# Causal attention in a three-stage transformer block: 64-row operands for two heads at a time, and a ring of three banks for the row maxima

**Trace summary.** One profiled execution on the slowest core, in us unless ns is written; L12 is line 12 of the kernel. 1 busy time (PEld: TensorE's weight loads), 2 busy tenths in 40 slices (PEclk: granted clock), 3 DMA queues, 4 the chain that ended last, 5 costly groups with the idle time before them and its releaser, 6 DMA issues. The chain is left out here.

```text
span 4629.4 us, 82419 instructions
## 1 busy us (share of the span) xinstructions
PE 3999.4 (86%) x26720; PEld 2776.4 (60%) x26720; DVE 3020.2 (65%) x6604; ACT 2325.8 (50%) x4681; POOL 1254.3 (27%) x1029
## 2 busy tenths in 40 slices
PE   5999898899999578888888888887999898999897
PEld 4888776788767333333333333325888676888775
DVE  3888744788744476675665766716888545888644
ACT  2666543566644114555455455563666543666532
POOL 2666400666500100000000000004666202666300
PEclk8999999999999858999999999998999998999998
DMA  3000100000000100000000000001000100000002
GB/s 128 1 0 0 44 0 13 1 0 0 0 7 0 39 2 2 2 3 3 3 3 3 3 3 2 3 37 50 1 0 0 44 0 13 1 0 0 7 0 73
DMA packets 43484, 56.96 MB, mean 12 GB/s; under 512 B 20016, under 2 KB 35200, under 8 KB 42496
## 3 DMA queue, kind: packets, MB, share of 16 engines
q1 hardware_dynamic: 43264, 54.16, 3.4%
HBM read 39.98 MB, written 12.59 MB: 11 GB/s over the span
## 5 line engine op out<-in xcount | busy, mean ns | idle before, releaser
L659 PE MATMUL banks<-arena 128*32 128x512 f32 (+14 forms) x5504 | 1131.1, 465 | 177.6 <-DVE arena L1621 108.7
L1621 DVE TENSOR_REDUCE arena<-banks 128x1 f32<-128x512 f32 (+3 forms) x1280 | 721.3, 606 | 203.6 <-PE banks L659 189.5
L659 PEld LDWEIGHTS banks<-arena 128*32 128x32 f32 (+3 forms) x5504 | 352.9, 111 | 825.7 <-DVE arena L1621 471.3
L1293 ACT ACTIVATE arena<-banks 128x1024 f32<-128x1024 f32 (+3 forms) x640 | 561.1, 895 | 463.7 <-PE banks L659 459.2
L1156 ACT ACTIVATE local_space<-local_space 128x256 f32<-128x256 f32 x1024 | 506.3, 496 | 399.0 <-DVE local_space L1443 399.0
L659 PE MATMUL banks<-local_space 64*128 64x256 f32 (+1 forms) x6144 | 505.6, 316 | 3.5 <-DVE local_space L1414 3.5
L1734 POOL TENSOR_TENSOR local_space<-local_space 128x1024 f32<-128x1024 f32 x128 | 302.0, 2359 | 623.9 <-DVE local_space L1391 623.9
L659 PEld LDWEIGHTS banks<-local_space 64*128 64x128 f32 (+1 forms) x6144 | 413.2, 155 | 65.7 <-issue 46.6
L1736 POOL TENSOR_TENSOR local_space<-local_space,half_neg 128x16 f32<-128x16 f32 x128 | 374.7, 2927 | 23.0 <-DVE local_space L1424 23.0
L1808 POOL COPY arena<-XA 128x512 f32 (+1 forms) x32 | 34.5, 1077 | 1273.7 <-DVE arena L1600 1252.0
L659 PE MATMUL banks<-wq_hi,hT_hi 128*128 128x512 f32 x768 | 316.2, 412 | 57.1 <-DVE layer_space L1457 56.1
(11 more groups left out here) (147 smaller groups left out, 7130.0 us busy)
## 6 DMA issues: line engine op xcount, KB each, us to landing
resid<-XB SPq DMA_DIRECT2D x2, 4098.0 KB, 12.6
layer_space<-in_tables SPq DMA_DIRECT2D x4, 2048.0 KB, 15.7
layer_space<-in_L_ffn_wqkv SPq DMA_DIRECT2D x4, 1536.0 KB, 11.3
XB<-resid SPq DMA_DIRECT2D x12, 512.0 KB, 7.3
layer_space<-in_L_ffn_w SPq DMA_DIRECT2D x8, 640.0 KB
arena<-in_L_attn_x SPq DMA_DIRECT2D x8, 512.0 KB, 5.0
out<-arena SPq DMA_DIRECT2D x8, 512.0 KB, 3.0
mlp_space<-in_L_ffn_w SPq DMA_DIRECT2D x20, 128.0 KB
```

The costliest lines, as they stand in the source:

```text
L659: return nc.tensor.matmul(*a, **k)
L1293: nc.scalar.activation(PR[:, t % 2, 2 * hp:2 * hp + 2, 0:w], banks[:, 2 * hp:2 * hp + 2, 0:w], ACT.Exp, scale=CSCALE).then_inc(e_done, 1)
L1621: nc.vector.reduce_max(MXP[:, r * HG + h, kc:kc + 1], banks[:, 4 + i % 2, 0:w], AX.X).then_inc(s1_max, 1)
```

**Timings so far.**

| | us |
|---|---|
| median of 3 runs | 4623.09 (4620.1 to 4632.78) |
| the profiled execution's own time | 4631.53 |
| its span in the profile | 4629.4 |
| TensorE (PE) busy | 3999.4 (86%) |
| VectorE (DVE) busy | 3020.2 (65%) |
| ScalarE (ACT) busy | 2325.8 (50%) |
| GpSimd (POOL) busy | 1254.3 (27%) |

**Task.**

```python
c_q = x @ W_dq
Q = (c_q @ W_uq).reshape(Bx, Sx, N_HEADS, D_K)
c_kv = x @ W_dkv
K = (c_kv @ W_uk).reshape(Bx, Sx, N_HEADS, D_K)
V = (c_kv @ W_uv).reshape(Bx, Sx, N_HEADS, D_K)
scores = jnp.einsum('bqhd,bkhd->bhqk', Q, K) / math.sqrt(D_K)
scores = jnp.where(causal, scores, -jnp.inf)
attn = jax.nn.softmax(scores, axis=-1)
out = jnp.einsum('bhqk,bkhd->bqhd', attn, V).reshape(Bx, Sx, N_HEADS * D_K)
return out @ W_o
```

**Change tried.** Q and K are now computed already transposed by full-float matmuls whose weights repeat each head's 16 columns three times; GpSimd splits them into a high part (f32r, TensorE's rounded float) and the remainder. A head takes 64 contraction rows (48 of parts, 2 of the maximum, the rest zero), two heads sit in the two halves of the 128 partitions, and both are multiplied by separate matmuls on their own row halves. Banks are taken by consumer: 0 to 3 as two pairs for what ScalarE reads (scores, products, values, transposed maxima), 4 to 6 as a ring for what VectorE reads (chunks, and the tail items flip, norm, out), 7 for the value sums. A chunk is now a pair of heads and two ring banks; where they are adjoining, one reduce serves both. The mask matmul of a diagonal chunk or score is kept for each head. The positions of the items in the plan are set anew. The diff, cut to its core:

```diff
-TERMS = 6
-KS = TERMS * CD
-MROWS = 3 * HG
+KS = 48
+KR = 64
...
-        PROJECT_AT = ((0, 1), (6, 7), (11, 12), (18, 19))
-        TURN_AT = ((3, 4, 5, 5), (9, 9, 10, 11), (14, 15, 16, 17), (21, 22, 23, 24))
+        PROD_AT = ((33, 34), (0, 1), (6, 7), (14, 15))
+        VALS_AT = (2, 9)
...
+        RING = (4, 5, 6)
+        PV = 7
+        BANKS_OF = dict(chunk=2, flip=1, norm=1, out=1)
...
 TensorE
+                def take_ring(kind, v, it):
+                    at = USES[kind].index((it, 0)) + BANKS_OF[it[0]] - 1 - len(RING)
+                    if at >= 0:
+                        wait_alone(pe, dve_free, freed_at(kind, v, *USES[kind][at]))
...
+                        for s in range(2):
+                            rows = slice(DC * s, DC * s + DC)
+                            last = mm(banks[:, turn_bank(kind, it) + s, :], q[rows, pair * P:(pair + 1) * P],
+                                      CT[rows, m * BLK:(m + 1) * BLK], start=True, stop=True)
...
-                        for h in range(2):
-                            for r in range(4):
-                                last = nc.tensor.transpose(shared16[0:KS, h * BLK + r * P:h * BLK + (r + 1) * P],
-                                                           STG[:, s, r * HG + 2 * hh + h, 0:KS], identb)
...
-                        last = mm(bank[:, 0:w], QT[par][0:KS, h, (4 * qb + r) * P:(4 * qb + r + 1) * P],
-                                  KTc[par][0:KS, h, kc * BLK:kc * BLK + w], start=True, stop=(kc < qb))
+                        for h in range(2):
+                            rows = slice(KR * h, KR * h + KR)
+                            last = mm(banks[:, ring_bank(kind, it, h), 0:w], QT[par][pair][rows, (4 * qb + r) * P:(4 * qb + r + 1) * P],
+                                      KTc[par][pair][rows, kc * BLK:kc * BLK + w], start=True, stop=(kc < qb))
...
 VectorE
-                        nc.vector.reduce_max(MXP[:, r * HG + h, kc:kc + 1], banks[:, 4 + i % 2, 0:w], AX.X).then_inc(s1_max, 1)
+                        if b1 == b0 + 1:
+                            nc.vector.reduce_max(MXP[:, g:g + 2, kc], banks[:, b0:b0 + 2, 0:w], AX.X).then_inc(dve_free, 2)
+                        else:
+                            for h, b in ((0, b0), (1, b1)):
+                                nc.vector.reduce_max(MXP[:, g + h, kc:kc + 1], banks[:, b, 0:w], AX.X).then_inc(dve_free, 1)
...
 GpSimd
+                def split(ready, v, par, m, pair):
+                    i = 2 * m + pair
+                    wait_alone(pool, act_free, ready)
...
+                    cp(HI, XS[pair]).then_inc(c_high, 1)
...
+                    gt(HM, HI.bitcast(F32), less, ALU.mult).then_inc(c_part, 1)
+                    wait_alone(pool, c_part, v * 8 + (i + 1))
+                    gt(QT[par][pair][:, m * BLK:(m + 1) * BLK], XS[pair][:, 0, :], HM[:, 0, :], ALU.add)
+                    gt(KTc[par][pair][:, m * BLK:(m + 1) * BLK], XS[pair][:, 1, :], HM[:, 1, :], ALU.add).then_inc(c_split, 1)
```

More of the change, by code:

```diff
@@ L79, in shape_constants @@
     none = np.full((P, P), NEG)
[L80 to L83, removed]
+    parts = np.zeros((P, P))
+    for h in (0, KR):
+        parts[h + 2 * CD:h + 3 * CD, 0] = -1.0
+        parts[h + KS:h + KS + 2, 0] = -1.0
+        parts[h + CD:h + 2 * CD, 1] = -1.0
+        parts[h + KS:h + KS + 2, 2] = 1.0
+    return np.concatenate([ident, mean, causal_q, causal_k, before, causal_q, before, causal_q, none, parts],
                           1).astype(np.float32)
-C_ID, C_MEAN, C_CQ, C_CK, C_ODD, C_EVEN, C_FIRST, C_PICK = (k * P for k in (0, 1, 2, 3, 4, 5, 7, 9))
+C_ID, C_MEAN, C_CQ, C_CK, C_ODD, C_EVEN, C_FIRST, C_PART = (k * P for k in (0, 1, 2, 3, 4, 5, 7, 9))
 NCONST = 10 * P
@@ L105, in macaron @@
         OWN_LOCAL = 16400
-        with nc.sbuf_tensor("arena", [P, SPACE], F32) as arena:
-            pass
+        OWN_CAUSAL = 10720
+        LATE = 6160
+        with ExitStack() as causal_ctx:
+            arena = causal_ctx.enter_context(nc.sbuf_tensor("arena", [P, OWN_CAUSAL], F32))
+            QT, KTc = ([[causal_ctx.enter_context(nc.sbuf_tensor(f"c_{name}{par}{pair}", [P, N], F32R)) for pair in range(2)]
+                        for par in range(2)] for name in ("q", "k"))
+            c_h = causal_ctx.enter_context(nc.sbuf_tensor("c_h", [P, 2 * BLK], F32R))
+            MT = causal_ctx.enter_context(nc.sbuf_tensor("c_mt", [P, BLK], F32R))
+            c_ms = causal_ctx.enter_context(nc.sbuf_tensor("c_ms", [P, 4 * 2 * HG], F32R))
+            late_space = causal_ctx.enter_context(nc.sbuf_tensor("late_space", [P, LATE], F32))
         layer_space = ctx.enter_context(nc.sbuf_tensor("layer_space", [P, SHARED_BY_LAYER], F32))
@@ L194, in macaron @@
         WD = cau.take(KD * P).rearrange("p (k n) -> p k n", k=KD)
-        WB = cau.take(NG * 192)
+        WB = cau.take(CH * CD)
+        WV = cau.take(CH * CD)
+        WQ = [cau.take(2 * P + HG * CD) for _ in range(2)]
         WO = [cau.take(D) for _ in range(2)]
-        CT = cau.take(BLK)
-        R1 = cau.take(512).rearrange("p (s r n) -> p s r n", s=2, r=4)
         MXP = cau.take(16 * 4).rearrange("p (g c) -> p g c", c=4)
         NM = cau.take(16)
-        NT1 = cau.take(16)
-        NT2 = cau.take(16)
         AC = cau.take(BLK)
@@ L207, in macaron @@
         VS = [cau.take(16 * HG * VW).rearrange("p (t h n) -> p t h n", t=16, h=HG) for _ in range(2)]
[L208 to L219, removed]
+        XS = [cau.take(2 * BLK).rearrange("p (s n) -> p s n", s=2) for _ in range(2)]
+        HM = cau.take(2 * BLK).rearrange("p (s n) -> p s n", s=2)
+        assert cau.at <= OWN_CAUSAL
+        HI = c_h.rearrange("p (s n) -> p s n", s=2)
+        MS = c_ms.rearrange("p (r h k) -> p r h k", r=4, k=2)
+        late = Cut(late_space)
+        PR = late.take(2 * HG * BLK).rearrange("p (b h n) -> p b h n", b=2, h=HG)
+        CT = late.take(N)
+        blocks = Cut(late_space)
         XIN = [blocks.take(4 * D).rearrange("p (r n) -> p r n", r=4) for _ in range(2)]
@@ L222, in macaron @@
         LNS = [blocks.take(KD * BLK).rearrange("p (k n) -> p k n", k=KD) for _ in range(2)]
-        QT = [cau.take(HG * N, BF16).rearrange("p (h n) -> p h n", h=HG) for _ in range(2)]
-        KTc = [cau.take(HG * N, BF16).rearrange("p (h n) -> p h n", h=HG) for _ in range(2)]
+        LVE = blocks.take(4)
+        LRS = blocks.take(4)
+        assert max(late.at, blocks.at) <= LATE
         phase_done = sem("phase_done")
@@ L388, in slot_plan @@
                 for m in range(4):
[L389 to L396, removed]
+                    for pair, t in enumerate(prod_at[m]):
+                        late[t].append(("prod", m, pair))
+                if kind == PROLOGUE:
+                    late[0] += [("first", 0), ("first", 1)]
+                for half, t in enumerate(vals_at):
+                    late[t].append(("vals", half))
+            pe_cost = {"flip": 0.55, "norm": 0.55, "out": 0.95, "prod": 1.0, "first": 1.0, "vals": 2.0, "maxima": 0.6}
+            dve_cost = {"flip": 0.8, "norm": 0.7, "out": 0.7, "split": 0.5}
+            chunks = [[(r, kc, pair) for r in range(4) for kc in range(qb + 1) for pair in range(2)] for qb in range(4)]
             def load(cost, t):
@@ L402, in main_load @@
                 qb, kt = STEPS[t]
-                return 0 if kind == PROLOGUE else 1.9 * (1 - max(kt - 4 * qb, 0) / 4) + (0.3 if kt >= 4 * qb else 0)
-            for share in range(15, 120):
+                return 0 if kind == PROLOGUE else 1.35 * (1 - max(kt - 4 * qb, 0) / 4) + (0.3 if kt >= 4 * qb else 0)
+            for share in range(15, 160):
                 full = [[] for _ in STEPS]
@@ new lines, in macaron @@
+        PV = 7
+        BANKS_OF = dict(chunk=2, flip=1, norm=1, out=1)
+        RINGED = [[it for items in plan_ for it in items if it[0] in BANKS_OF] for plan_ in PLANS]
+        USES = [[(it, k) for it in items for k in range(BANKS_OF[it[0]])] for items in RINGED]
+        N_FULL = [len(items) for items in RINGED]
+        N_USES = [len(uses) for uses in USES]
+        SPARE = -N_USES[MIDDLE] % len(RING)
+        RING_AT = [0, N_USES[PROLOGUE] % 3] + [(N_USES[PROLOGUE] + N_USES[FIRST]) % 3] * 2
@@ new lines, in macaron @@
+        RING_AT.append((RING_AT[LAST] + N_USES[LAST]) % 3)
+        TAKES_TURN = ("first", "prod", "vals", "maxima")
+        TURNS = [[it if it[0] in TAKES_TURN else ("scores", t, it[1]) for t, items in enumerate(plan_) for it in items
+                  if it[0] in TAKES_TURN or it[0] == "scores"] for plan_ in PLANS]
+        N_TURN = [len(items) for items in TURNS]
+        assert all(n % 2 == 0 for n in N_TURN)
+        for kind in (PROLOGUE, FIRST, MIDDLE):
+            at = TURNS[kind].index
+            assert at(("vals", 0)) < at(("maxima", 0)) and at(("vals", 1)) < at(("maxima", 2))
+            assert max(at(("vals", 1)), at(("prod", 3, 1))) < at(("prod", 0, 0))
@@ new lines, in macaron, with before_slot, full_at @@
+        for c in range(2):
```

(165 more changed lines are left out.)

260 lines of the change are left out of this document (88 added, 172 removed).

**Forecast.** No engine was taken as always full in the causal loop; they wait on one another in order. Gains of 7 x 28 = 196 us, some 20 (last slot) and about 17 (opening) gave 4623 - 233 = 4390 us, range 4280 to 4550.

**Effect.** Change in run time: +5.1%.

The changed kernel takes 4863.91 us (4855.45 to 4865.49, four runs) against 4624.61 us (four runs): a ratio of 1.0512, with a 95% interval of 1.0492 to 1.0531. It is slower by about 239 us, where a gain of 233 us was forecast.

The account below looks back on a forecast made before the run.

Parts of the forecast that it names:

- The price of the refill: Causal loop: after a joint maximum nothing is ready and TensorE must refill; 0.35 us each, 53 times, 19 us against VectorE.
- the 96 us of work left to VectorE: VectorE per causal slot: 120 us, less 16 us of copies and 8 us from joint maxima, leaves 96 us.
- the forecast 148: Causal loop: a slot expected at 148 us, where it took about 176 us before.
- The saving of 0.146 us per joint maximum: VectorE's chunk maxima: about 0.15 us of fixed cost saved by 53 of 80 pairs, 8 us per slot.
- The strongest way to end slower: Loop: TensorE less busy, clock falls to 0.50, matmuls double, slot 180 us or more, about 4650 us; slower had chance 0.10.
- Packing two heads: TensorE: two heads' products on 64 rows each overlap, so scores and chunks should take nearly half.
- 28 us less per slot in all: Causal loop: each of seven slots gains 28 us, 196 us together.
- The last slot: Final slot, TensorE busy 91 of 100 us before: expected to gain some 20 us.
- The copies taken from VectorE: VectorE: splitting and placing copies go, nine adding up to about 88 us of 1,000, 16 us per slot.
- the transposes taken from TensorE: TensorE: the 128 small transposes per slot go; new full-float products add about 8 us.
- GpSimd's new work: GpSimd: about 60 us of splitting per slot, within its idle time.
- The opening: Stretch before the causal loop: expected to gain about 17 us.

**Why the prediction was wrong.**

The main cause of the slowdown is the moment at which the joint maximum gives back its banks. One instruction now reads two of the ring's three banks and frees both only at its end. The next pair needs two banks, and the kernel waits for both before its first matmul. One of them is free, the other is held, so TensorE refills nothing for 1.23 us, and after that VectorE waits for weights, matmuls and the handover. With each maximum taken alone, and nothing else altered, the kernel took 4559 us and not 4864; with the maxima still taken alone but both banks released with the second one, it took 4859 us. A wait for each bank ahead of its own matmul would let the first matmul of a pair run under the joint maximum; that was not tried.

**The price of the refill, and who pays it.** The prediction saw this wait ("after a joint maximum nothing is ready, and TensorE must first refill"), set 0.35 us for it, 53 times per slot, or 19 us, put it on VectorE alone, and let the slot still come out at 148 us. This is the step that failed. The price was too small by far: the trace shows 1.02 us of idle time ahead of a wide joint maximum, where single maxima have 0.23 us ahead of each. Ahead of all maxima VectorE stood idle for 711 us, against 204 us before the change and 386 us with single maxima. But the price alone would not have given the result: 53 times 1.02 us is 54 us, and with the 96 us of work left to VectorE that makes 150 us, hardly more than the forecast 148. The measured slot was 207 us (178 before, 168 with single maxima). The wait is not VectorE's alone. TensorE takes its items in one fixed order, so while it stands at a chunk for a bank, the scores behind it stand too, and the exponentials with them. So the wait adds to the slot and doesn't lie beside the other engines' work. The saving of 0.146 us per joint maximum (1226 against 1372 ns) is real, and in a slot it is 53 x 0.146 = 8 us, as forecast; the waits that it brought are several times that.

**The clock.** The strongest way to end slower was given as a clock that falls to 0.50 because TensorE is less busy, with a slot of 180 us or more and a time of about 4650 us. The clock did fall in the loop, from 0.97 to 0.77 over the same 200 us. That is a mixture of the levels of 2.4 and 1.2 GHz (granted 1.00 and 0.50): 20 us stretches show between 0.50 and 0.99. But for the most part it came with the waits and was not their cause. With single maxima the same packed matmuls kept 0.92. With one more matmul ahead of each pair, the kernel with joint maxima got its clock up to 0.87 and took 5076 us, 212 us more. With each head's chunk and score matmuls over all 128 rows, so that two heads don't overlap, the joint maximum cost 204 us at clocks of about 0.95 against 1.00. With packed heads it cost 305 us: the further 100 us go along with the clock's fall to 0.76, and these runs don't part them from the packing. So how much of the loss the clock itself makes up stays open, up to about a third. The Trainium skill ("TensorE: Matmul & The Clock Gate", section "A second HAM failure mode: psum-queue depth-cycling") tells of a kernel in which short idle times between groups of matmuls, as it cycled through PSUM banks, made the clock swing between its two levels. The trace agrees: the only difference between 0.92 and 0.78 in this loop was when two banks were released.

**Packing two heads.** The prediction expected 28 us less per slot in all, much of it from TensorE's shorter stream. The packing itself works: two 512-wide matmuls on the two row halves took 0.50 us from the first start to the last end at full clock, and 0.70 us over full rows. But it moved the end by only 60 us (4619 us with full rows, 4559 with halves, single maxima in both), some 8 us per slot, and the granted clock went down from 1.00 to 0.92 with it, which may have taken part of the gain back. That a slot would shrink by what its engines are spared was wrong in itself: no engine was full, and even with single maxima a slot shrank by 11 us (178.3 to 167.5) and not by 28, and so that kernel's 4559 us lie above the forecast range of 4280 to 4550 too. The last slot shows it without any maxima or joint release. It was to gain 20 us. Here it is before, and then with packed heads and single maxima:

```profile
3010.00:3103.00 93.00, 86.26 (x590) 27.93 (x592) 11.03 (x20) 69.96 (x85) 0.00 (x0) 1.00 0.01 1
```

```profile
2931.00:3023.00 92.00, 84.92 (x584) 30.20 (x582) 11.02 (x20) 69.72 (x84) 0.00 (x0) 1.00 0.00 1
```

At a clock of 1.00 in both, the slot with packed scores took 91.6 us where it had taken 92.2. With joint maxima in the kernel it took 96.3 us. What holds this slot was not tested.

**The rest.** The copies taken from VectorE were put at 16 us per slot (they are ten lines of its program that add up to 88 us per 1,000, and not nine), and the transposes taken from TensorE came on top; the kernel with single maxima and full-row matmuls has all of that and stands at 0.9986 of before. Where that part of the gain went was not tested. GpSimd's new work was not seen to hold anything up, as forecast: it was busy 46 us of 200, and with single maxima 57. The opening, forecast 17 us shorter, ended 23 us later with joint maxima and 4 us earlier with single ones.

**What to carry to other kernels.**

Before two instructions are joined to save their fixed cost, ask what each one's end releases, and what the producer could have done with half of it. In a ring of three banks with items of two, a joint release turned an overlap into strict turns; the price was TensorE's whole refill on each such turn (1.02 us of idle time and not 0.46 for a pair), and in a fixed order everything that stood behind it paid too. A saving on one engine counts only where that engine is what the others wait for. A test costs one line: keep the single instructions and delay their release, or the other way round.

**What the runs showed of the hardware that was not expected.**

A fall of the granted clock can be a result of waits. With equal matmuls in equal number, the loop ran at 0.92 or at 0.78 over the same 200 us, and only the moment at which VectorE released two banks differed. And adding 160 matmuls of 384 columns per slot raised the clock from 0.76 to 0.87 and still cost 212 us, in a loop in which TensorE waits for banks.

A maximum over two adjoining banks costs 1226 ns for 1024 columns against 686 ns for 512. So joining two saves 146 ns. The 0.15 us was forecast; that reading over the border of two banks costs nothing more is what the trace adds.
